# The per-tile gram product of a feature-interaction kernel, as three fp32r passes in place of one plain fp32 product

## The chip, the cores and the metric

The kernel runs on one core of one Trainium2 chip. The metric is device time in microseconds of one execution, from first to last instruction with what lies around it; the tables below give the median of several runs and one execution that the hardware profiler recorded. TensorE is called PE in the profile, and its weight loads PEld; VectorE is DVE, ScalarE is ACT, GpSimd is POOL, SyncE, which only issues transfers here, is SP.

## The reference, cut to what matters

```python
e = stack([tbl_f[ids[:, f]] for f in range(40)], axis=1)      # x0: [B=1024, M=40, D=16]
x = e
for k in (k0, k1, k2):                                        # each [128, H, 40]
    x = einsum('bhd,bmd,ohm->bod', x, e, k)
    outputs.append(sum(x, axis=-1))                           # [B, 128]
h = concatenate([outputs[0], outputs[1], outputs[2], dense_ctx], axis=1)
h = maximum(h @ W_top1 + b_top1, 0); h = maximum(h @ W_top2 + b_top2, 0)
y = h @ W_top3                                                # [1024, 1]
```

The third layer's result is only needed summed over d. So the kernel never forms the third layer's product: for each sample it makes the gram `sum_d x2[o, d] * x0[m, d]`, a 128 x 40 matrix, and one column more with `sum_d x2[o, d]`, and multiplies the grams with k2 later.

## The kernel before, in words

The batch is cut into 32 groups of 32 samples, a group into 4 tiles of 8 samples, so that 8 samples x 16 values of d fill the 128 partitions. A tile's second layer is ten chunks ("slots", 40 in a group) of four values of m. A chunk is three fp32r matmuls of 512 columns into one of five PSUM banks (`second_layer`, L407, L408, L411): x1 hi part with k1 hi, x1 hi with k1 lo, x1 lo with k1 hi. The string `KINDS` says who takes the bank: ACT multiplies it by x0 into one of several partial sums (`weight_chunk`, L547), or DVE multiplies and adds (`add_chunk`, L634). POOL adds ACT's partial sums (L346). DVE then folds what is left into x2 of the tile (`sum_tile`, L644), [128 partitions (b, d), 128 o].

The gram of a tile (`gram_of_tile`, L420) is one plain fp32 matmul: x2 is the stationary operand, and the moving operand has 8 x 41 = 328 columns. That operand is `blocks`: x0 transposed, laid out block-diagonally so that the columns of sample b are nonzero in the 16 partitions of sample b alone, with a column of ones for each sample. POOL zeroes `blocks` at the start (L362) and sets the ones (L367); for every group SP copies the 8 diagonal blocks from `x0t` by 8 DMAs (`load_blocks`, L260). `x0t` is made by PE transposes (L397) into the PSUM bank `x1_ps` and one ACT copy (`keep_x0t`, L536). ACT takes the gram from PSUM (`keep_gram`, L553).

Every engine's program is an order written out by hand. In PE's program the gram of tile j-2 stands after chunk 4 of tile j, the transposes of the next group after slot 3, and its first layer (`first_layer`, L387, plain fp32) after the slots in `P_SLOTS`. `sum_tile` of the tile before stands after DVE's chunk 4. After the last group PE runs the gram of tile 2, opens four products of the top layers with `open_h1` (L435, L436, eight plain fp32 matmuls), runs the gram of tile 3 and starts the third layer (L428). SP's program issues all DMAs but the gathers on one queue. At the start these are the constants, x0 of the first two groups, k2 and the weights of the top (L287 to L294), and then the blocks of group 0. After that, for each group g: ids of g+3, rows and x0 of g+2, blocks of g+1.

Of the kernel before, what the change touches and what calls it, by code (L numbers as in the profile page):

```python
# [26 lines left out]
B, M, D, O = 1024, 40, 16, 128  # L27
# [3 lines left out]
NG = B // GB  # L31
# [57 lines left out]
SUM_AT = 4  # L89
GRAM_AT = 4  # L90
X0T_SLOT = 3
LOOKUPS = [2, 4, 4]


# [37 lines left out]
def cin_tower(nc, ids, table_starts, tables, dense_t, k0_pairs, k0_swapped, k1_t, k2_t, w1_z, w1_dense, b1,  # L132
# [5 lines left out]
    with ExitStack() as ctx:  # L138
# [27 lines left out]
        x1_hi, x1_lo = sb("x1_hi", [O, 2, GN], f32r), sb("x1_lo", [O, 2, GN], f32r)  # L166
        x0t = sb("x0t", [128, 2, NT, M])
        sums = sb("sums", [128, 2, NSUM + NA, MC * O])
        x2 = sb("x2", [128, 2, O])
        blocks = sb("blocks", [128, 2, NT, TB, M1])  # L170

        gram = sb("gram", [O, M1, QB])
        z0 = sb("z0", [O, B])
# [38 lines left out]
        taken_vec, taken_sca = sem("taken_vec"), sem("taken_sca")  # L212
        terms_added = sem("terms_added")
        x2_summed = sem("x2_summed")
        gram_made, gram_kept = sem("gram_made"), sem("gram_kept")

        STORES = LP + WRAP // LM
# [13 lines left out]
        @block.sync  # L231
        def _(sp):
            def load_ids(g):
                if g > 1:
                    sp.wait_ge(idx_ready, g - 1)
                sp.dma_start(ids_sb[:, g % 2], ids[g:g + 1].rearrange("g p k -> (g p) k")
                             ).then_inc(ids_loaded[g % 2], 16)

            def load_x0(g):

                if g > 0:
                    sp.wait_ge(x1_made, g)
                sp.wait_ge(rows_stored[g % 2], dmas(g, STORES))
                at = slice(g * GB, (g + 1) * GB)
                row = x0_rows[0:M, at, :].rearrange("m b d -> m (b d)")
                sp.dma_start(xa[:, :], row.unsqueeze(1).to_broadcast([M, RC, GN])).then_inc(xa_loaded, 16)
                for c in range(NP):
                    r = x0_rows[RC * c:RC * c + M, at, :].rearrange("m b d -> m (b d)")
                    windows = bass.AP(r.tensor, r.offset, [r.ap[0], [r.ap[0][0], RC], r.ap[1]],
                                      runtime_checks=r.runtime_checks)  # L250
                    sp.dma_start(pairs[:, c, :], windows).then_inc(rot_loaded[c], 16)  # L251

            def load_blocks(g):

                sp.wait_ge(x0t_ready, g + 1)
                if g > 1:
                    sp.wait_ge(gram_made, (g - 1) * NT)
                for b in range(TB):
                    n = slice(b * D, (b + 1) * D)
                    sp.dma_start(blocks[n, g % 2, :, b, 0:M], x0t[n, g % 2]).then_inc(blocks_loaded[g % 2], 16)  # L260

            def store_rows(g):
                sp.wait_ge(gathered[g % 2], dmas(g, LM))
                at = slice(g * GB, (g + 1) * GB)
                for first in (0, M):
                    for part in range(LP if first == 0 else WRAP // LM):
                        m = first + part * LM
                        sp.dma_start(x0_rows[m:m + LM, at, :].rearrange("m b d -> b m d"),
                                     rows[part * GB:(part + 1) * GB, g % 2]).then_inc(rows_stored[g % 2], 16)

            load_ids(0)
            sp.dma_start(starts[:, :], table_starts).then_inc(starts_loaded, 16)
            load_ids(1)
            sp.dma_start(w0[:, :, :], k0_pairs).then_inc(w0_loaded, 16)
            sp.dma_start(w0_raw, k0_swapped.rearrange("p c o -> p (c o)")).then_inc(w0_loaded, 16)
            sp.dma_start(k1_raw, k1_t).then_inc(k1_loaded, 16)
            sp.dma_start(mask[:, :], block_mask).then_inc(small_loaded, 16)
            sp.wait_ge(zeroed, 3)
# [12 lines left out]
            sp.dma_start(w3_sb[:, :], w3).then_inc(late_loaded, 16)
            sp.dma_start(b1_sb[:, :], b1).then_inc(late_loaded, 16)
            sp.dma_start(b2_sb[:, :], b2).then_inc(late_loaded, 16)
            sp.dma_start(dense_sb[0:F_DENSE, :], dense_t[:, 0:QB]).then_inc(dense_loaded, 16)  # L294
            sp.wait_ge(blocks_set, 2)
            load_blocks(0)
            for g in range(NG):


                if g + 3 < NG:  # L300
                    load_ids(g + 3)
                if g + 2 < NG:
                    store_rows(g + 2)
                    load_x0(g + 2)
                if g + 1 < NG:
                    load_blocks(g + 1)
                if g > 0 and g % QG == 0:
                    wait_taken(sp, ("h1", g // QG - 1, NH1 - 1))
                    sp.dma_start(dense_sb[0:F_DENSE, :], dense_t[:, g // QG * QB:(g // QG + 1) * QB]
                                 ).then_inc(dense_loaded, 16)  # L310
            wait_taken(sp, ("out", NQ - 1, 0))
            sp.dma_start(out, y_sb[:, :]).then_inc(out_stored, 16)
            sp.wait_ge(out_stored, 16)

        @block.gpsimd
        def _(pool):
# [40 lines left out]
            for g in range(2):  # L357
                wait_idx(g)
                for k in range(LM):
                    gather(g, k)  # L360

            nc.gpsimd.memset(blocks[:, :, :, :, :].rearrange("n e j b m -> n (e j b m)"), 0.0  # L362
                             ).then_inc(blocks_zeroed, 1)
            pool.wait_ge(small_loaded, (1 + RC) * 16)
            pool.wait_ge(blocks_zeroed, 1)
            for e in range(2):
                nc.gpsimd.tensor_copy(blocks[:, e, :, :, M:M1],  # L367
                                      mask[:, :].unsqueeze(1).unsqueeze(3).to_broadcast([128, NT, TB, 1])
                                      ).then_inc(blocks_set, 1)
            set_idx(2)  # L370
# [7 lines left out]
        def _(pe):  # L378
# [34 lines left out]
            def gram_of_tile(g, j):  # L413
                k = g * NT + j
                if j == 0:
                    pe.wait_ge(blocks_loaded[g % 2], dmas(g, TB))
                if k > 0:
                    pe.wait_ge(gram_kept, k)
                pe.wait_ge(x2_summed, k + 1)
                nc.tensor.matmul(gram_ps[:, 0:TB * M1], x2[:, j % 2], blocks[:, g % 2, j].rearrange("n b m -> n (b m)"),  # L420
                                 start=True, stop=True).then_inc(gram_made, 1)

            def third_layer(q):
                wait_bank(("z2", q, 0))
# [93 lines left out]
        def _(act):  # L518
# [10 lines left out]
            def keep_x0t(g):  # L529

                act.wait_ge(x0t_made, g + 1)
                if g > 1:
                    wait_taken(act, ("y", g - 2, VEC[-1]))
                    act.wait_ge(blocks_loaded[g % 2], dmas(g - 2, TB))
                transposed = x1_ps[:, 0:NT * PR].rearrange("n (j m r) -> n j m r", j=NT, r=RC)
                nc.scalar.activation(x0t[:, g % 2], transposed[:, :, :, 0], ACT.Copy).then_inc(x0t_ready, 1)  # L536

            def weight_chunk(g, s):
# [6 lines left out]
                for r in range(MC):  # L545
                    o, m = slice(r * O, (r + 1) * O), c * MC + r
                    ins = nc.scalar.activation(weighted[:, o], y[:, o], ACT.Copy, scale=x0t[:, g % 2, j, m:m + 1])  # L547
                ins.then_inc(taken_sca, 1)

            def keep_gram(g, j):  # L550
                act.wait_ge(gram_made, g * NT + j + 1)
# [20 lines left out]
            def group(g):  # L572
                act.wait_ge(x0t_ready, g + 1)
                for s in range(NY):
# [4 lines left out]
                        keep_xa(g + 1)  # L579
                    if g + 1 < NG and s == X0T_SLOT:  # L580
                        keep_x0t(g + 1)
                    if c == GRAM_AT + 1:
                        if j > 1:
                            keep_gram(g, j - 2)
# [11 lines left out]
            round_x1(0)  # L596
            for g in range(NG):
                group(g)
            keep_gram(NG - 1, 2)
            keep_gram(NG - 1, 3)  # L600
            act.wait_ge(late_loaded, 7 * 16)
# [8 lines left out]
        def _(dve):  # L610
# [27 lines left out]
            def sum_tile(g, j):  # L638
                k = g * NT + j
                wait_taken(dve, ("y", g, slots_of("V", j)[-1]))  # L640
                dve.wait_ge(terms_added, k * NA + NA)
                if k > 1:
                    dve.wait_ge(gram_made, k - 1)
                nc.vector.tensor_reduce(x2[:, j % 2], sums[:, j % 2, 0:NSUM].rearrange("n s (r o) -> n o (s r)", o=O),  # L644
                                        AX.X, ALU.add).then_inc(x2_summed, 1)

            def group(g):
                dve.wait_ge(x0t_ready, g + 1)
                for s in VEC:
# [5 lines left out]
                        sum_tile(g - 1, NT - 1)  # L655
                    if g + 1 < NG and s in PAIR_SLOTS:
                        pair_products(g + 1, PAIR_SLOTS.index(s))
                    if g + 1 < NG and s == X1_SLOT_VEC:
                        low_x1(g + 1)
                    if g + 1 < NG and s == Z0_SLOT_VEC:  # L660
# [75 lines left out]
```

## Time and profile before

| | us |
|---|---|
| median of 3 runs | 1333.65 (1332.07 to 1334.53) |
| the profiled execution | 1334.78 |
| its span, first to last instruction | 1333.0 |
| PE busy | 1295.1 |
| DVE, ACT, POOL busy | 989.9, 938.5, 980.6 |

The profiled execution is 1.1 us above the median. Its time is 1.8 us more than its span. Busy time of PE is not time at its peak: matmuls overlap, and their ends are modelled, so what a matmul costs is read from the start of one to the start of the next.

### The profile page before, as it was taken

The page shows a single profiled execution, that of the slowest core. Times are in us where ns is not written, and L with a number is a line of the kernel's source. Part 1 is how long each engine was busy: PE and PEld are TensorE (multiplying, and loading weights), DVE is VectorE, ACT ScalarE, POOL GpSimd, SP SyncE. Part 2 cuts the span into 40 slices and gives each one's busy share as a digit, 9 for nine tenths or more (in the row PEclk, how much of TensorE's full clock was granted, in tenths as well). Part 3 has the DMA queues.
Part 4 walks back from the last instruction along what each step waited for, and adds up shares of the span by engine and source line. Part 5 has one row for each costly group of instructions (what it writes and reads, how often), then busy time and mean ns, then how long its engine had stood idle before and what let it go on. Part 6 is the DMA issues. An engine that isn't in the chain of part 4 may idle for free.

```text
span 1333.0 us, 19476 instructions
## 1 busy us (share of the span) xinstructions
PE 1295.1 (97%) x5200; PEld 968.8 (73%) x5200; DVE 989.9 (74%) x2469; ACT 938.5 (70%) x3330; POOL 980.6 (74%) x871
## 2 busy tenths in 40 slices
PE   1799999999999999999999999999999999999998
PEld 0577777777777777777787777777778777777777
DVE  3678888888628888888835888888882788888880
ACT  1577877777547787787736777778772777777781
POOL 7778888888628888888854888888882688888570
PEclk9999999999999999999999999999999999999999
DMA  5622222212211222222202212222220222221100
GB/s 171 190 68 68 69 68 62 51 49 52 65 40 32 67 69 69 69 68 69 67 4 68 58 45 49 60 66 69 68 69 5 65 69 69 68 63 46 31 1 1
DMA packets 135108, 81.10 MB, mean 61 GB/s; under 512 B 98325, under 2 KB 103509, under 8 KB 134742
## 3 DMA queue, kind: packets, MB, share of 16 engines
q1 hardware_dynamic: 124758, 77.22, 20.4%
q0 software_dynamic: 10240, 2.64, 2.3%
q8 instruction: 41, 0.67, 0.2%
q14 instruction: 69, 0.57, 0.1%
HBM read 73.24 MB, written 3.94 MB: 58 GB/s over the span
## 4 chain that ended last, share of the span: by engine, by line
PE 94%; POOL 2%; SPq 2%; DMA 1%; issue 1%; ACT 0%; DVE 0%; POOLq 0%
PE y_ps L407 22%; PE y_ps L408 22%; PE y_ps L411 22%; PE x_ps L387 14%; PE gram_ps L420 5%; PE y_ps L428 5%; POOL rows L329 2%; PE y_ps L448 1%; PE x_ps L397 1%; SPq L260 1%; PE y_ps L444 1%; PE y_ps L439 1%; DMA blocks<-x0t 1%; SPq L251 0%; PE y_ps L436 0%
## 5 line engine op out<-in xcount | busy, mean ns | idle before, releaser
L547 ACT ACTIVATE sums<-y_ps,x0t 128x128 f32<-128x128 f32 x3072 | 864.1, 388 | 262.8 <-PE y_ps L411 261.0
L346 POOL TENSOR_TENSOR sums<-sums 128x512 f32<-128x512 f32 x512 | 663.3, 1296 | 258.4 <-ACT sums L547 242.3
L634 DVE SCALAR_TENSOR_TENSOR sums<-y_ps,x0t,sums 128x128 f32<-128x128 f32 x2048 | 572.9, 343 | 280.5 <-PE y_ps L411 279.9
L407 PE MATMUL y_ps<-k_hi,x_hi 128*128 128x512 f32 x1280 | 615.4, 481 | 0.8 <-ACT x_hi L521 0.8
L411 PE MATMUL y_ps<-k_hi,x_lo 128*128 128x512 f32 x1280 | 507.4, 396 | 0.0
L408 PE MATMUL y_ps<-k_lo,x_hi 128*128 128x512 f32 x1280 | 507.3, 396 | 0.0
L329 POOL DMA_INDIRECT rows<-in_tables,idx x320 | 310.3, 970 | 59.5 <-issue 50.6
L407 PEld LDWEIGHTS y_ps<-k_hi,x_hi 128*128 128x128 f32 x1280 | 241.3, 189 | 102.9 <-issue 52.7
L408 PEld LDWEIGHTS y_ps<-k_lo,x_hi 128*128 128x128 f32 x1280 | 242.1, 189 | 100.5 <-issue 51.0
L411 PEld LDWEIGHTS y_ps<-k_hi,x_lo 128*128 128x128 f32 x1280 | 241.1, 188 | 57.9 <-DVE x_lo L619 0.4
L644 DVE TENSOR_REDUCE x<-sums 128x128 f32<-128x1024 f32 x128 | 255.5, 1996 | 1.6 <-issue 1.3
L387 PE MATMUL x_ps<-pairs,w 120*128 120x512 f32 x448 | 231.0, 598 | 1.2 <-DVE pairs L615 1.1
L615 DVE TENSOR_TENSOR pairs<-pairs,xa_ps 120x512 f32<-120x512 f32 x224 | 151.9, 678 | 12.7 <-DMA pairs<-x_rows 9.1
L387 PEld LDWEIGHTS x_ps<-pairs,w 120*128 120x128 f32 x448 | 85.7, 192 | 30.5 <-DVE pairs L615 3.1
L420 PE MATMUL gram_ps<-blocks,x 128*128 128x328 f32 x256 | 92.4, 442 | 4.2 <-DMA blocks<-x0t 3.5
L428 PE MATMUL y_ps<-gram,k_sb 128*128 128x256 f32 x320 | 69.8, 380 | 0.6 <-ACT gram L553 0.6
L428 PEld LDWEIGHTS y_ps<-gram,k_sb 128*128 128x128 f32 x320 | 60.8, 190 | 10.5 <-issue 2.6
L553 ACT ACTIVATE gram<-gram_ps 128x328 f32<-128x328 f32 x128 | 58.9, 460 | 4.4 <-PE gram_ps L420 4.4
L420 PEld LDWEIGHTS gram_ps<-blocks,x 128*128 128x128 f32 x256 | 48.5, 190 | 16.3 <-DMA blocks<-x0t 4.0
L561 ACT ACTIVATE z<-y_ps 128x256 f32<-128x256 f32 x4 | 1.5, 384 | 68.8 <-PE y_ps L428 68.8
L397 PE MATMUL x_ps<-ident,xa 120*128 120x120 f32 x128 | 18.9, 270 | 28.9 <-DMA xa<-x_rows 28.9
L397 PEld LDWEIGHTS x_ps<-ident,xa 120*128 120x128 f32 x128 | 15.7, 142 | 33.4 <-issue 29.3
(37 smaller groups left out, 226.1 us busy)
## 6 DMA issues: line engine op xcount, KB each, us to landing
pairs<-x_rows SPq DMA_DIRECT2D x224, 240.0 KB
xa<-x_rows SPq DMA_DIRECT2D x32, 240.0 KB
rows<-in_tables,idx POOLq DMA_INDIRECT x320
blocks<-x0t SPq DMA_DIRECT2D x256, 10.0 KB
x_rows<-rows SPq DMA_DIRECT2D x192, 20.0 KB, 1.7
gram<-in_k_t SPq DMA_DIRECT2D x1, 2560.0 KB, 11.6
k_sb<-in_k_t SPq DMA_DIRECT2D x1, 2560.0 KB
w_sb<-in_w_z SPq DMA_DIRECT2D x1, 768.0 KB
```

Source lines behind the costliest of these rows:

```text
L329: nc.gpsimd.indirect_dma_start(rows[:, g % 2, k], None, tables, bass.IndirectOffsetOnAxis(ap=idx[:, g % 2, k:k + 1], axis=0)).then_inc(gat ...
L346: nc.gpsimd.tensor_tensor(sums[:, j % 2, 1], sums[:, j % 2, 1], sums[:, j % 2, place(s)], ALU.add).then_inc(terms_added, 1)
L387: ins = nc.tensor.matmul(x1_ps[:, :], w0[:, c, :], pairs[:, c, :], start=c == 0, stop=c == NP - 1)
L407: nc.tensor.matmul(ps[:, :], x1_hi[:, g % 2, n], k1_hi[:, k], start=True, stop=False)
L408: nc.tensor.matmul(ps[:, :], x1_hi[:, g % 2, n], k1_lo[:, k], start=False, stop=False)
L411: nc.tensor.matmul(ps[:, :], x1_lo[:, g % 2, n], k1_hi[:, k], start=False, stop=True).then_inc(made, 1)
L420: nc.tensor.matmul(gram_ps[:, 0:TB * M1], x2[:, j % 2], blocks[:, g % 2, j].rearrange("n b m -> n (b m)"), start=True, stop=True).then_inc ...
L428: ins = nc.tensor.matmul(zp, k2_sb[:, m, :], gram[:, m, :], start=m == 0, stop=m == M - 1)
L547: ins = nc.scalar.activation(weighted[:, o], y[:, o], ACT.Copy, scale=x0t[:, g % 2, j, m:m + 1])
L615: nc.vector.tensor_tensor(pairs[:, c, :], pairs[:, c, :], xa_ps[0:PR, :], ALU.mult).then_inc(pairs_ready, 1)
L634: ins = nc.vector.scalar_tensor_tensor(acc[:, o], y[:, o], x0t[:, g % 2, j, m:m + 1], acc[:, o], ALU.mult, ALU.add)
L644: nc.vector.tensor_reduce(x2[:, j % 2], sums[:, j % 2, 0:NSUM].rearrange("n s (r o) -> n o (s r)", o=O), AX.X, ALU.add).then_inc(x2_summed, 1)
```

## The change

x2 and x0t are each split into a hi part, rounded to fp32r by an ACT copy, and a lo part, the difference, made by DVE. The gram of a tile becomes three fp32r matmuls into the same PSUM bank: x2 hi with blocks hi, x2 hi with blocks lo, x2 lo with blocks hi. There are now two sets of diagonal blocks, so SP issues 16 DMAs for a group and POOL zeroes two arrays. `sum_tile` no longer waits for an earlier gram; `round_x2` does.

```diff
+X2_HI_AT, X2_LO_AT = 6, 9
+X0T_LO_SLOT = 7
...
             def load_blocks(g):
-                sp.wait_ge(x0t_ready, g + 1)
+                sp.wait_ge(x0t_hi_ready, g + 1)
+                sp.wait_ge(x0t_lo_ready, g + 1)
                 if g > 1:
                     sp.wait_ge(gram_made, (g - 1) * NT)
                 for b in range(TB):
                     n = slice(b * D, (b + 1) * D)
-                    sp.dma_start(blocks[n, g % 2, :, b, 0:M], x0t[n, g % 2]).then_inc(blocks_loaded[g % 2], 16)
+                    sp.dma_start(blocks_hi[n, g % 2, :, b, 0:M].bitcast(f32), x0t_hi[n, g % 2].bitcast(f32)).then_inc(blocks_loaded[g % 2], 16)
+                    sp.dma_start(blocks_lo[n, g % 2, :, b, 0:M].bitcast(f32), x0t_lo[n, g % 2].bitcast(f32)).then_inc(blocks_loaded[g % 2], 16)
...
-            nc.gpsimd.memset(blocks[:, :, :, :, :].rearrange("n e j b m -> n (e j b m)"), 0.0
-                             ).then_inc(blocks_zeroed, 1)
+            for blocks in (blocks_hi, blocks_lo):
+                nc.gpsimd.memset(blocks[:, :, :, :, :].bitcast(f32).rearrange("n e j b m -> n (e j b m)"), 0.0
+                                 ).then_inc(blocks_zeroed, 1)
...
             def gram_of_tile(g, j):
...
-                pe.wait_ge(x2_summed, k + 1)
-                nc.tensor.matmul(gram_ps[:, 0:TB * M1], x2[:, j % 2], blocks[:, g % 2, j].rearrange("n b m -> n (b m)"),
-                                 start=True, stop=True).then_inc(gram_made, 1)
+                pe.wait_ge(x2_hi_ready, k + 1)
+                pe.wait_ge(x2_lo_ready, k + 1)
+                ps = gram_ps[:, 0:TB * M1]
+                hi = blocks_hi[:, g % 2, j].rearrange("n b m -> n (b m)")
+                lo = blocks_lo[:, g % 2, j].rearrange("n b m -> n (b m)")
+                nc.tensor.matmul(ps, x2_hi[:, j % 2], hi, start=True, stop=False)
+                nc.tensor.matmul(ps, x2_hi[:, j % 2], lo, start=False, stop=False)
+                nc.tensor.matmul(ps, x2_lo[:, j % 2], hi, start=False, stop=True).then_inc(gram_made, 1)
...
+                nc.scalar.activation(x0t_hi[:, g % 2], transposed[:, :, :, 0], ACT.Copy).then_inc(x0t_hi_ready, 1)
                 nc.scalar.activation(x0t[:, g % 2], transposed[:, :, :, 0], ACT.Copy).then_inc(x0t_ready, 1)
...
+            def round_x2(g, j):
+                k = g * NT + j
+                act.wait_ge(x2_summed, k + 1)
+                if k > 1:
+                    act.wait_ge(gram_made, k - 1)
+                nc.scalar.activation(x2_hi[:, j % 2], x2[:, j % 2], ACT.Copy).then_inc(x2_hi_ready, 1)
...
+            round_x2(NG - 1, NT - 1)
             keep_gram(NG - 1, 2)
             keep_gram(NG - 1, 3)
...
-                if k > 1:
-                    dve.wait_ge(gram_made, k - 1)
...
+            def low_x2(g, j):
+                dve.wait_ge(x2_hi_ready, g * NT + j + 1)
+                nc.vector.tensor_tensor(x2_lo[:, j % 2], x2[:, j % 2], x2_hi[:, j % 2].bitcast(f32), ALU.subtract
+                                        ).then_inc(x2_lo_ready, 1)
+
+            def low_x0t(g):
+                dve.wait_ge(x0t_hi_ready, g + 1)
+                dve.wait_ge(x0t_ready, g + 1)
+                nc.vector.tensor_tensor(x0t_lo[:, g % 2], x0t[:, g % 2], x0t_hi[:, g % 2].bitcast(f32), ALU.subtract
+                                        ).then_inc(x0t_lo_ready, 1)
```

`round_x2` of a tile stands in ACT's program after chunk 6 of the next tile, `low_x2` in DVE's after chunk 9, and `low_x0t` of the next group after slot 7.

On PE, around a gram in the last group; `x_lo` and `x_hi` of `gram_ps` are the parts of x2, those of `y_ps` the parts of x1. Before:

```order
L411 MATMUL y_ps<-k_hi,x_lo 128x512
L420 MATMUL gram_ps<-blocks,x 128x328 [waits x2_summed,gram_kept]
L407 MATMUL y_ps<-k_hi,x_hi 128x512 [waits taken_sca]
L408 MATMUL y_ps<-k_lo,x_hi 128x512
L411 MATMUL y_ps<-k_hi,x_lo 128x512
```

The same place in the change:

```order
L421 MATMUL y_ps<-k_hi,x_lo 128x512
L434 MATMUL gram_ps<-blocks_hi,x_hi 128x328 [waits x2_lo_ready,x2_hi_ready,gram_kept]
L435 MATMUL gram_ps<-blocks_lo,x_hi 128x328
L436 MATMUL gram_ps<-blocks_hi,x_lo 128x328
L417 MATMUL y_ps<-k_hi,x_hi 128x512 [waits taken_sca]
L418 MATMUL y_ps<-k_lo,x_hi 128x512
```

One plain fp32 matmul has become three fp32r ones at the same place, and the wait for x2 a wait for both of its parts.

On SP, the blocks of group 0 behind the last constants, and what follows them. Before:

```order
L293 DMA b_sb<-in_b 128x2
L294 DMA dense_sb<-in_dense_t 16x256
L260 DMA blocks<-x0t 16x4x40 [waits x0t_ready,blocks_set]
L260 DMA blocks<-x0t 16x4x40 x7
L236 DMA ids_sb<-in_ids 128x10 [waits idx_ready]
L268 DMA x_rows<-rows 32x10x16 [waits gathered0]
```

In the change, where the pair of L268 and L269 comes eight times:

```order
L302 DMA b_sb<-in_b 128x2
L303 DMA dense_sb<-in_dense_t 16x256
L268 DMA blocks_hi<-x0t_hi 16x4x40 [waits x0t_lo_ready,x0t_hi_ready,blocks_set]
L269 DMA blocks_lo<-x0t_lo 16x4x40
...
L243 DMA ids_sb<-in_ids 128x10 [waits idx_ready]
L277 DMA x_rows<-rows 32x10x16 [waits gathered0]
```

Eight more issues stand between the constants and the ids of group 3.

On ACT, the end of its program, where the gram of the last tile is awaited. Before:

```order
L547 ACTIVATE sums<-y_ps,x0t 128x128 [waits made]
L547 ACTIVATE sums<-y_ps,x0t 128x128 x3
L553 ACTIVATE gram<-gram_ps 128x41x8 [waits gram_made] x2
L561 ACTIVATE z<-y_ps 128x256 [waits made,late_loaded]
L563 ACTIVATE h<-y_ps,b_sb 128x256 [waits made] x4
```

In the change:

```order
L571 ACTIVATE x_hi<-x 128x128 [waits gram_made,x2_summed]
L563 ACTIVATE sums<-y_ps,x0t 128x128 [waits made]
L563 ACTIVATE sums<-y_ps,x0t 128x128 x3
L571 ACTIVATE x_hi<-x 128x128 [waits gram_made,x2_summed]
L576 ACTIVATE gram<-gram_ps 128x41x8 [waits gram_made] x2
L584 ACTIVATE z<-y_ps 128x256 [waits made,late_loaded]
```

The rounding of the last x2 now stands ahead of the keeping of the last two grams.

## Rows read from the trace of the kernel before

**Rows 1.** The page: busy time by engine, and the chain that ended last by line.

```profile
PE 1295.1 (97%) x5200; PEld 968.8 (73%) x5200; DVE 989.9 (74%) x2469; ACT 938.5 (70%) x3330; POOL 980.6 (74%) x871
...
PE y_ps L407 22%; PE y_ps L408 22%; PE y_ps L411 22%; PE x_ps L387 14%; PE gram_ps L420 5%; PE y_ps L428 5%; POOL rows L329 2%; PE y_ps L448 1%; PE x_ps L397 1%; SPq L260 1%; PE y_ps L444 1%; PE y_ps L439 1%; DMA blocks<-x0t 1%; SPq L251 0%; PE y_ps L436 0%
```

**Rows 2.** Waits (engine, line, waited for: us in total, times, longest).

```profile
PE gram_ps L420 <- DMA blocks<-x0t: 3.5, 1, 3.5
PEld y_ps L407 <- ACT sums L547: 1.3, 3, 0.4
```

**Rows 3.** Instruction groups by line (operands, shapes, count, busy us, mean ns).

```profile
L420 PE MATMUL gram_ps<-blocks,x 128*128 128x328 f32 x256 | 92.4, 442 | 4.2 <-DMA blocks<-x0t 3.5 <-DVE x L644 0.6
```

**Rows 4.** Timeline around one gram (start us, us, engine, line, operands).

```profile
1234.85 0.57 PE L397 MATMUL x_ps<-ident,xa 120*128 120x120 f32 x4
...
1235.16 0.19 PEld L407 LDWEIGHTS y_ps<-k_hi,x_hi 128*128 128x128 f32 x1
...
1235.27 0.19 PEld L408 LDWEIGHTS y_ps<-k_lo,x_hi 128*128 128x128 f32 x1
1235.50 0.40 PE L408 MATMUL y_ps<-k_lo,x_hi 128*128 128x512 f32 x1
...
1235.73 0.40 PE L411 MATMUL y_ps<-k_hi,x_lo 128*128 128x512 f32 x1
...
1235.97 0.72 PE L420 MATMUL gram_ps<-blocks,x 128*128 128x328 f32 x2
...
1236.53 0.19 PEld L408 LDWEIGHTS y_ps<-k_lo,x_hi 128*128 128x128 f32 x1
```

**Rows 5.** The chain that ended last, 59 to 67 us.

```profile
59.09 0.60 SPq L260
...
59.73 6.68 DMA blocks<-x0t
```

**Rows 6.** Timeline of SP's queue, 51 to 85 us.

```profile
51.53 8.79 SPq L260 DMA_DIRECT2D blocks<-x0t  x8
...
67.04 2.86 SPq L268 DMA_DIRECT2D x_rows<-rows  x6
...
79.07 5.86 SPq L260 DMA_DIRECT2D blocks<-x0t  x8
```

**Rows 7.** Stretch 66 to 72 us (busy by engine, granted clock, DMA share, GB/s).

```profile
66.00:72.00 6.00, 5.55 (x16) 3.44 (x16) 0.20 (x1) 1.66 (x7) 0.38 (x1) 0.72 0.20 21
```

**Rows 8.** Timelines of DVE and ACT, 150 to 158 us.

```profile
150.96 1.13 DVE L634 SCALAR_TENSOR_TENSOR sums<-y_ps,x0t,sums 128x128 f32<-128x128 f32 x4 [0.28 <-PE y_ps L411]
152.00 2.02 DVE L644 TENSOR_REDUCE x<-sums 128x128 f32<-128x1024 f32 x1
...
153.49 4.43 ACT L547 ACTIVATE sums<-y_ps,x0t 128x128 f32<-128x128 f32 x16
```

**Rows 9.** Timeline of the first 45 us: POOL, ACT and DVE.

```profile
27.37 0.30 ACT L536 ACTIVATE x0t<-x_ps 128x160 f32<-128x160 f32 x1 [0.58 <-PE x_ps L397]
...
27.60 0.69 DVE L615 TENSOR_TENSOR pairs<-pairs,xa_ps 120x512 f32<-120x512 f32 x1 [2.95 <-DMA pairs<-x_rows]
...
32.95 2.30 POOL L362 MEMSET blocks<- 128x2624 f32 x1
...
44.95 1.30 POOL L346 TENSOR_TENSOR sums<-sums 128x512 f32<-128x512 f32 x1 [6.43 <-ACT sums L547]
```

**Rows 10.** Timeline of the tail, 1299 to 1305 us.

```profile
1299.90 0.60 DVE L634 SCALAR_TENSOR_TENSOR sums<-y_ps,x0t,sums 128x128 f32<-128x128 f32 x2
...
1301.79 1.90 DVE L644 TENSOR_REDUCE x<-sums 128x128 f32<-128x1024 f32 x1 [1.29 <-issue]
...
1302.60 0.59 PE L436 MATMUL y_ps<-dense_sb,w1d_sb 128*128 128x256 f32 x2
...
1303.84 0.79 PE L420 MATMUL gram_ps<-blocks,x 128*128 128x328 f32 x2 [0.64 <-DVE x L644]
...
1304.66 0.44 ACT L553 ACTIVATE gram<-gram_ps 128x328 f32<-128x328 f32 x1 [4.38 <-PE gram_ps L420]
```

More of the change, by code:

```diff
@@ L168, in cin_tower @@
         sums = sb("sums", [128, 2, NSUM + NA, MC * O])
+        x0t_hi, x0t_lo = sb("x0t_hi", [128, 2, NT, M], f32r), sb("x0t_lo", [128, 2, NT, M], f32r)
         x2 = sb("x2", [128, 2, O])
-        blocks = sb("blocks", [128, 2, NT, TB, M1])
+        x2_hi, x2_lo = sb("x2_hi", [128, 2, O], f32r), sb("x2_lo", [128, 2, O], f32r)
+        blocks_hi = sb("blocks_hi", [128, 2, NT, TB, M1], f32r)
+        blocks_lo = sb("blocks_lo", [128, 2, NT, TB, M1], f32r)
         gram = sb("gram", [O, M1, QB])
@@ L214, in cin_tower @@
         x2_summed = sem("x2_summed")
+        x2_hi_ready, x2_lo_ready = sem("x2_hi_ready"), sem("x2_lo_ready")
+        x0t_hi_ready, x0t_lo_ready = sem("x0t_hi_ready"), sem("x0t_lo_ready")
         gram_made, gram_kept = sem("gram_made"), sem("gram_kept")
@@ L360, in _ @@
                     gather(g, k)
-            nc.gpsimd.memset(blocks[:, :, :, :, :].rearrange("n e j b m -> n (e j b m)"), 0.0
-                             ).then_inc(blocks_zeroed, 1)
+            for blocks in (blocks_hi, blocks_lo):
+                nc.gpsimd.memset(blocks[:, :, :, :, :].bitcast(f32).rearrange("n e j b m -> n (e j b m)"), 0.0
+                                 ).then_inc(blocks_zeroed, 1)
             pool.wait_ge(small_loaded, (1 + RC) * 16)
-            pool.wait_ge(blocks_zeroed, 1)
+            pool.wait_ge(blocks_zeroed, 2)
             for e in range(2):
-                nc.gpsimd.tensor_copy(blocks[:, e, :, :, M:M1],
+                nc.gpsimd.tensor_copy(blocks_hi[:, e, :, :, M:M1],
                                       mask[:, :].unsqueeze(1).unsqueeze(3).to_broadcast([128, NT, TB, 1])
@@ L415, in gram_of_tile @@
                 if j == 0:
-                    pe.wait_ge(blocks_loaded[g % 2], dmas(g, TB))
+                    pe.wait_ge(blocks_loaded[g % 2], dmas(g, 2 * TB))
                 if k > 0:
                     pe.wait_ge(gram_kept, k)
-                pe.wait_ge(x2_summed, k + 1)
-                nc.tensor.matmul(gram_ps[:, 0:TB * M1], x2[:, j % 2], blocks[:, g % 2, j].rearrange("n b m -> n (b m)"),
-                                 start=True, stop=True).then_inc(gram_made, 1)
+                pe.wait_ge(x2_hi_ready, k + 1)
[6 more added lines that the diff above has]
+                nc.tensor.matmul(ps, x2_lo[:, j % 2], hi, start=False, stop=True).then_inc(gram_made, 1)
             def third_layer(q):
@@ L533, in keep_x0t @@
                     wait_taken(act, ("y", g - 2, VEC[-1]))
-                    act.wait_ge(blocks_loaded[g % 2], dmas(g - 2, TB))
+                    act.wait_ge(blocks_loaded[g % 2], dmas(g - 2, 2 * TB))
                 transposed = x1_ps[:, 0:NT * PR].rearrange("n (j m r) -> n j m r", j=NT, r=RC)
+                nc.scalar.activation(x0t_hi[:, g % 2], transposed[:, :, :, 0], ACT.Copy).then_inc(x0t_hi_ready, 1)
                 nc.scalar.activation(x0t[:, g % 2], transposed[:, :, :, 0], ACT.Copy).then_inc(x0t_ready, 1)
@@ L581, in group @@
                         keep_x0t(g + 1)
+                    if c == X2_HI_AT and j > 0:
+                        round_x2(g, j - 1)
+                    elif c == X2_HI_AT and g > 0:
+                        round_x2(g - 1, NT - 1)
                     if c == GRAM_AT + 1:
@@ L657, in group @@
                         pair_products(g + 1, PAIR_SLOTS.index(s))
+                    if c == X2_LO_AT and j > 0:
+                        low_x2(g, j - 1)
+                    elif c == X2_LO_AT and g > 0:
+                        low_x2(g - 1, NT - 1)
+                    if g + 1 < NG and s == X0T_LO_SLOT:
+                        low_x0t(g + 1)
                     if g + 1 < NG and s == X1_SLOT_VEC:
@@ L675, in _ @@
             sum_x1(0)
+            low_x0t(0)
             for g in range(NG):
@@ L678, in _ @@
             sum_tile(NG - 1, NT - 1)
+            low_x2(NG - 1, NT - 1)
 def kernel(**inputs):
```

## Prediction

> **What bounds the kernel now.** I read the page first. PE is busy for 97% of the span, and the chain that ended last is PE's own instructions almost throughout: the three lines of the second layer at 22% each, the first layer at 14%, the gram at 5% [rows 1]. Then the waits: what PE's side waited for inside the steady stretch is next to nothing, 1.3 us in three waits of a weight load for a bank that ACT had yet to empty, against one wait of 3.5 us at the start, when the first gram waits for the DMA of its blocks [rows 2]. So from there to the tail a microsecond taken off PE's own queue is a microsecond off the run, and one added is one added, as long as DVE (74%), ACT (70%) and POOL (74%) still keep up. Last I read timelines: one gram in the steady state, the first gram with SP's queue, and the tail, because the change touches those three places differently.
>
> **The passes of a gram.** Busy times overlap, so I use starts. The gram is recorded as two instructions, 256 for 128 tiles [rows 3]. It starts at 1235.97, and the second-layer matmul behind it has begun streaming when the next weight load is let in, at 1236.53: 0.56 us [rows 4]. The 328 columns four times at 2.4 GHz, the granted clock here, are 0.547; I take 0.555. For fp32r the same place has 512 columns: L408 starts at 1235.50, L411 at 1235.73, the gram at 1235.97, so two passes take 0.47, 0.235 each [rows 4]. 512 columns at 2.4 GHz are 0.2133, which leaves 0.0215 that plain fp32 does not show. No row has an fp32r pass of 328 columns, so it must be bounded:
>
> - without the remainder: 328 / 2.4 GHz = 0.1367, three passes 0.41, 0.145 less than now;
> - remainder in proportion to columns: 0.235 x 328 / 512 = 0.1505, three passes 0.452, 0.103 less;
> - remainder fixed per pass: 0.158, three passes 0.474, 0.081 less;
> - each pass as long as a weight load is recorded, 0.19 [rows 4]: 0.57, 0.015 more;
> - each pass as long as with 512 columns: 0.705, 0.15 more.
>
> The fourth is bounded away by a row: behind the four short transposes the weight load of L407 begins at 1235.16 and that of L408 at 1235.27, 0.11 later, though each is recorded at 0.19 [rows 4]. So 128 columns of fp32r weights can be in place in 0.11, and the stream of 0.137 should hide that. I take the fixed remainder, because a swap of weights comes once per pass whatever its columns. Then 128 grams x 0.081 = **10.4 us off**; the ends are 18.6 off and 19.2 on.
>
> The Trainium skill, "TensorE: Matmul & The Clock Gate", section "Back-to-back issue gap", gives N / 2.4 + 2.5 ns between warm matmuls, hence 0.216 for 512 columns; the row of this case shows 0.235, so the measurement decides for the value above. By the page's figure alone three passes would be an estimated 0.418 and the 128 grams 17.6 us shorter.
>
> **The first gram.** PE stands still for 3.5 us until the blocks land at 59.73 + 6.68 = 66.41 [rows 2, 5], so PE wanted them near 62.9. SP issued eight from 51.53 to 60.32 [rows 6]; where nothing blocked it, one took 0.60 and the next followed 0.64 later [rows 5]. Eight more at 0.64 end the issue at 65.44. If the additional ones land within the lag of those before, nothing is added; if the last again lands 6.68 after its own issue begins (64.8), that is 71.5, 5.1 later. The lag of 6.68 was made by k2 and the top weights ahead in the queue, which the later eight find partly gone, so I take the middle, **2.6 us on**. That wait is nowhere covered: the chain runs through it. The mean granted clock of 66 to 72 is 0.72 [rows 7], that is some 3.4 us at 1.2 GHz after PE had stood still, at a cost of 1.7. I leave this as it is, with 1.7 either way.
>
> **Later groups on SP.** The 16 issues take twice 5.86, so SP is ready for the ids near 91 instead of 85 [rows 6], while a group lasts some 40 us (1295 / 32). The blocks of group 1 are used after the 24 slots of its first tiles, past 100 us. Behind them on the queue stand the ids, rows and x0 of later groups. At the first one, the rows at 67.04 become issuable just after the shifted blocks and ids end (65.44 + 0.6): hidden, but with 1 us to spare; if that cover went, x0 of group 2 would come later by the excess, and it isn't needed before the next group.
>
> **Copies and subtractions.** ACT gets 128 copies of 128 columns and 32 of 160; a neighbour of 128 columns costs 4.43 / 16 = 0.28 [rows 8], one of 160 costs 0.30 [rows 9]: 45 us on an engine that is idle for 390 [rows 1]. DVE gets as many subtractions; at 1.13 / 4 = 0.28 [rows 8] also 45 us, against 340 idle. What hides them is not spread evenly: from 150.96 on DVE runs without a pause through a reduce, and ACT takes 16 pieces from 153.49 on in one run [rows 8]. In that stretch the five banks are the cover, and PE has no wait there now. A bank that came late by 0.3 to 0.6 could cost that much once in a group, 32 x 0.3 = 10 us at most; the rows of before show no such wait and I put 0. SP waits for the lo part of x0t, made at slot 7, but stands in its queue behind x0 of the group after next, which comes later: 0.
>
> **The start.** POOL zeroes a second array, 2.30 more; it then idles 6.43 until ACT's first sums [rows 9]. The added copy ahead of x0t moves it from 27.67 to 27.97, and PE's next matmul also waits for the products of DVE that end at 28.29 [rows 9]. Both 0.
>
> **The tail.** DVE's last chunk ends at 1300.50 [rows 10], and the lo part of tile 2's x2 now stands behind it, so its gram starts after 1300.9 instead of about 1299.0. The eight matmuls of `open_h1` follow it and now end near 1304.8 instead of 1303.19 (1302.60 + 0.59). Beside that, x2 of the last tile is ready at 1303.69 (1301.79 + 1.90); ACT rounds it (0.3 to 0.4 with the wait), and must then keep the gram of tile 2, 0.44, before PE may write the bank again: 1304.7. The two paths agree; the last gram starts near 1304.8 instead of 1303.84. It is 0.08 shorter, which is counted above: **0.9 us on**.
>
> **Sum.** -10.4 + 2.6 + 0.9 = -6.9 us. The profiled execution of 1334.78 would be 1327.9, and the median 1333.65 would be 1326.8, 0.5% less. A measurement of this kernel can tell about 0.2% (2.7 us) from no change.
>
> **Rivals.**
>
> 1. fp32r at the column rate: the remainder goes with the columns, or isn't there. For it: plain fp32 needs no remainder at the same swap of weights. Against: all 3840 fp32r passes of the second layer are in the same rhythm. Sum: -13.2 or -18.6 + 3.5, that is 1324.0 or 1318.6. Chance 0.20. The page's figure named above would give an estimated 1319.5.
> 2. Weights bound the short pass (the other side): a stationary operand of 4-byte values must be there before each pass, and 0.137 of streaming no longer covers it. For it: the load is recorded at 0.19 [rows 4], and plain fp32 used two loads per gram, now three. Against: the 0.11 between two loads. At 0.19 a pass the change costs 1.9 + 3.5 = 5.4, 1339.0; from (0.555 - 3.5 / 128) / 3 = 0.176 a pass on, the kernel is slower than before. Chance 0.13.
> 3. The gain is given back: the first gram waits at the upper end (5.1, with 1.7 more of low clock), or banks come late by the added copies and subtractions on ACT and DVE. From 7.7 us of such losses against the 3.5 assumed, the result is within the noise: 1331 to 1336. For it: the unbroken runs of DVE and ACT. Against: PE's 1.3 us of waits. Chance 0.12.
>
> The forecast has 0.55. So faster has 0.75, the same 0.12, slower 0.13. The forecast's own range is 1323 to 1330; to leave out no more than 2 in 10 I go down to 1319 (rival 1) and up to 1335 (rival 3, and the start of rival 2).
>
> **What would show it.** The gram's three lines should start 0.158 apart, and 0.47 lie from the first to the next weight load of the second layer. The wait of the first gram for its blocks should be near 6 us. The last gram should start 1 us later relative to the last reduce. PE's waits for banks should stay under 3 us in all. The prediction is wrong if the passes come 0.19 apart or more, or if a new wait for banks of some 0.1 us appears in every group.

## The result and the profile after

The changed kernel takes 1329.29 us in the median (1326.49 to 1330.26, 7 runs) against 1333.65 (1332.07 to 1335.34, 7 runs): ratio 0.9964, 95% interval 0.9952 to 0.9975. That is 4.4 us less; 6.9 were forecast, in a range of 1319 to 1335. The profiled execution took 1329.74, its span is 1327.8, 5.2 less than before.

The page of the changed kernel first: busy time, the chain that ended last by line, and three groups of its instructions (line, operands, shapes, count | busy us, mean ns | idle before).

```profile
PE 1287.5 (97%) x5328; PEld 979.8 (74%) x5328; DVE 1073.1 (81%) x2629; ACT 969.3 (73%) x3490; POOL 988.8 (74%) x872
...
PE y_ps L417 22%; PE y_ps L418 22%; PE y_ps L421 22%; PE x_ps L397 14%; PE y_ps L443 5%; POOL rows L338 2%; PE gram_ps L434 1%; PE gram_ps L436 1%; PE gram_ps L435 1%; DVE sums L662 1%; PE y_ps L463 1%; PE x_ps L407 1%; PE y_ps L450 1%; PE y_ps L451 1%; SPq L268 1%
...
L675 DVE TENSOR_TENSOR x_lo<-x,x_hi 128x128 fp32r<-128x128 f32 x128 | 97.2, 759 | 0.4 <-ACT x_hi L571 0.4
L571 ACT ACTIVATE x_hi<-x 128x128 fp32r<-128x128 f32 x128 | 46.2, 361 | 3.7 <-DVE x L670 3.6
L434 PE MATMUL gram_ps<-blocks_hi,x_hi 128*128 128x328 f32 x128 | 40.7, 318 | 5.8 <-DMA blocks_lo<-x0t_lo 3.0 <-DVE x_lo L675 2.8
```

PE still bounds the kernel [rows 1]. The gram's share of the chain fell from 5% to three times 1%. The row of L434 names the blocks again and a wait of 2.8 us for the lo part of x2; before, the wait for x2 was 0.6 [rows 3]. DVE's subtraction L675 has a mean of 0.76 us.

One gram of the steady state in the timeline (start us, us, engine, line), the counterpart of [rows 4]:

```profile
1284.79 0.39 PE L421 MATMUL y_ps<-k_hi,x_lo 128*128 128x512 f32 x1
...
1285.02 0.31 PE L434 MATMUL gram_ps<-blocks_hi,x_hi 128*128 128x328 f32 x1
...
1285.17 0.31 PE L435 MATMUL gram_ps<-blocks_lo,x_hi 128*128 128x328 f32 x1
...
1285.32 0.31 PE L436 MATMUL gram_ps<-blocks_hi,x_lo 128*128 128x328 f32 x1
...
1285.47 0.39 PE L417 MATMUL y_ps<-k_hi,x_hi 128*128 128x512 f32 x1
```

The starts lie 0.15 apart, so a gram takes 0.45 where it took 0.555. The chain at the first gram, the counterpart of [rows 5]:

```profile
65.14 3.34 DMA blocks_lo<-x0t_lo
68.48 0.04 issue
68.52 0.42 PE gram_ps L434
```

The blocks land at 68.48, 2.1 later than before. And the tail, the counterpart of [rows 10], with two stretches after it (us; busy of PE, PEld, DVE, ACT, POOL; granted clock, DMA share, GB/s):

```profile
1287.65 3.99 POOL L355 TENSOR_TENSOR sums<-sums 128x512 f32<-128x512 f32 x3 [0.54 <-ACT sums L563]
...
1290.62 1.17 DVE L675 TENSOR_TENSOR x_lo<-x,x_hi 128x128 fp32r<-128x128 f32 x1
...
1291.94 0.61 PE L434 MATMUL gram_ps<-blocks_hi,x_hi 128*128 128x328 f32 x1 [2.80 <-DVE x_lo L675]
...
1298.64 0.50 PE L434 MATMUL gram_ps<-blocks_hi,x_hi 128*128 128x328 f32 x1
```

```profile
1289.00:1292.00 3.00, 0.20 (x2) 0.09 (x1) 2.96 (x9) 1.11 (x5) 2.53 (x2) 0.85 0.00 0
1292.00:1298.00 6.00, 6.00 (x16) 4.97 (x17) 1.96 (x2) 0.64 (x2) 0.00 (x0) 0.51 0.00 0
```

The gram of tile 2 of the last group stands still for 2.80 us. PE has next to nothing else from 1289 to 1292, then the granted clock is 0.51, 1.2 GHz, for six microseconds, and the eight matmuls of `open_h1` run at half speed. The last gram starts at 1298.64 behind them.

**Where the 5.2 us of span come from.** Three stretches are cut by two grams. The gram of tile 2 of the last group was due at 1299.03 before (one row of the timeline of before):

```profile
1299.03 0.71 PE L420 MATMUL gram_ps<-blocks,x 128*128 128x328 f32 x2
```

and at 1291.94 - 2.80 = 1289.14 after.

| stretch | before | after | difference | forecast |
|---|---|---|---|---|
| to the first gram | 66.45 | 68.52 | +2.1 | +2.6 |
| first gram to the due time of the gram of tile 2, 126 grams | 1232.6 | 1220.6 | -12.0 | -10.4 for 128 |
| from there to the end of the span | 34.0 | 38.7 | +4.7 | +0.9 |

### The profile page after: what moved, and what is told of

It is laid out like the page before. It is cut to its first block, busy times and chain, and to the rows that moved or that the text cites. A ratio compares the mean times of both kernels' runs of the same rounds, so it can differ in the third digit from the quotient of the medians.

```text
span 1327.8 us, 20499 instructions
## 1 busy us (share of the span) xinstructions
PE 1287.5 (97%) x5328; PEld 979.8 (74%) x5328; DVE 1073.1 (81%) x2629; ACT 969.3 (73%) x3490; POOL 988.8 (74%) x872
## 4 chain that ended last, share of the span: by engine, by line
PE 93%; SPq 2%; POOL 2%; DVE 2%; issue 1%; DMA 1%; ACT 0%
PE y_ps L417 22%; PE y_ps L418 22%; PE y_ps L421 22%; PE x_ps L397 14%; PE y_ps L443 5%; POOL rows L338 2%; PE gram_ps L434 1%; PE gram_ps L436 1%; PE gram_ps L435 1%; DVE sums L662 1%; PE y_ps L463 1%; PE x_ps L407 1%; PE y_ps L450 1%; PE y_ps L451 1%; SPq L268 1%
## 5 line engine op out<-in xcount | busy, mean ns | idle before, releaser
L417 PE MATMUL y_ps<-k_hi,x_hi 128*128 128x512 f32 x1280 | 599.8, 469 | 0.8 <-ACT x_hi L536 0.8
L338 POOL DMA_INDIRECT rows<-in_tables,idx x320 | 315.8, 987 | 59.0 <-issue 48.5
L397 PEld LDWEIGHTS x_ps<-pairs,w 120*128 120x128 f32 x448 | 82.7, 191 | 20.4 <-DVE pairs L643 4.7
L675 DVE TENSOR_TENSOR x_lo<-x,x_hi 128x128 fp32r<-128x128 f32 x128 | 97.2, 759 | 0.4 <-ACT x_hi L571 0.4
L443 PEld LDWEIGHTS y_ps<-gram,k_sb 128*128 128x128 f32 x320 | 60.7, 190 | 10.4 <-issue 2.3
L571 ACT ACTIVATE x_hi<-x 128x128 fp32r<-128x128 f32 x128 | 46.2, 361 | 3.7 <-DVE x L670 3.6
L434 PE MATMUL gram_ps<-blocks_hi,x_hi 128*128 128x328 f32 x128 | 40.7, 318 | 5.8 <-DMA blocks_lo<-x0t_lo 3.0
```

Of the source, the lines that this page charges most:

```text
L338: nc.gpsimd.indirect_dma_start(rows[:, g % 2, k], None, tables, bass.IndirectOffsetOnAxis(ap=idx[:, g % 2, k:k + 1], axis=0)).then_inc(gat ...
L397: ins = nc.tensor.matmul(x1_ps[:, :], w0[:, c, :], pairs[:, c, :], start=c == 0, stop=c == NP - 1)
L417: nc.tensor.matmul(ps[:, :], x1_hi[:, g % 2, n], k1_hi[:, k], start=True, stop=False)
L443: ins = nc.tensor.matmul(zp, k2_sb[:, m, :], gram[:, m, :], start=m == 0, stop=m == M - 1)
L675: nc.vector.tensor_tensor(x2_lo[:, j % 2], x2[:, j % 2], x2_hi[:, j % 2].bitcast(f32), ALU.subtract).then_inc(x2_lo_ready, 1)
```

## The experiments

Each runs beside the kernel before, whose median on that chip was 1333.8 to 1333.9; line numbers are of the run's own kernel.

### The tail, by order on PE

```diff
-            gram_of_tile(NG - 1, 2)
             for o in range(NH1):
                 open_h1(NQ - 1, o)
+            gram_of_tile(NG - 1, 2)
             gram_of_tile(NG - 1, 3)
```

Expected: 

> One edit to the changed kernel: after the last group PE opens the four top-layer products before the gram of tile 2 instead of after it. Theory (the tail loses 4.9 us because that gram stands still for 2.8 us for the lo part of x2, and the matmuls behind it then run some 6 us at 1.2 GHz): the wait falls under 0.5 us, the granted clock stays at 2.4 GHz up to the third layer or drops for no more than one short stretch, the last gram starts some 6 us after the last slot's instead of 10.4, time about 1325 (-4). Rival 1 (the clock drops there for a reason of its own): the wait goes, the low stretch stays, time about 1327.5. Rival 2 (the tail is bound by POOL's last sums and the chain reduce, round, subtract, so that PE's order is of no account): same time, 1329.

Measured: 1326.35 us, ratio 0.9942 (0.9928 to 0.9956). Its timeline and one stretch, with columns as above:

```profile
1290.85 0.50 PE L434 MATMUL gram_ps<-blocks_hi,x_hi 128*128 128x328 f32 x1
...
1293.03 0.39 PE L434 MATMUL gram_ps<-blocks_hi,x_hi 128*128 128x328 f32 x1 [1.37 <-ACT gram L576]
```

```profile
1287.00:1294.00 7.00, 5.35 (x25) 4.14 (x24) 5.47 (x12) 2.55 (x10) 3.04 (x3) 1.00 0.00 0
```

The gram of tile 2 no longer waits, the clock stays at 2.4 GHz, and the last gram comes at 1293.03 instead of 1298.64. It now waits 1.37 us for ACT to keep the gram of tile 2, the order of ACT's last rows that the prediction had named. Against the change the time fell by 2.9 instead of 4. The profiled span is 5.7 shorter, but this profile is of the fastest of six runs (1324.0 to 1328.2) and that of the change of one of its slowest (1326.5 to 1330.3). Wait and low clock both went with PE's order, so the order makes the larger part of the tail's loss; the 1.37 us are left.

### What makes the subtraction slow

```diff
-                nc.vector.tensor_tensor(x2_lo[:, j % 2], x2[:, j % 2], x2_hi[:, j % 2].bitcast(f32), ALU.subtract
-                                        ).then_inc(x2_lo_ready, 1)
+                with nc.allow_low_precision(reason="one input"):
+                    nc.vector.tensor_reduce(x2_lo[:, j % 2], x2[:, j % 2].unsqueeze(2), AX.X, ALU.add
+                                            ).then_inc(x2_lo_ready, 1)
```

Expected: 

> The subtraction that makes the lo part of x2 is replaced by a DVE reduce over an axis of one element, which reads x2 alone (the lo part is then a copy of x2, so that part of the computation is left out). Theory (a DVE instruction with two inputs in SBUF is held until POOL's running addition ends): the line falls from a mean of 0.76 us to under 0.35 whatever POOL does, the gram of tile 2 in the last group waits about 1.9 us instead of 2.8, steady state of PE as it is, time 0.9 less, or up to 4 less if the clock then holds. Rival 1 (any DVE instruction from SBUF to SBUF at this place is that slow): the line stays near 0.7. Rival 2 (the longer subtraction costs PE time in every group): more than 4 us less, and PE's groups shorter than 36.35 us.

Measured: 1325.15 us, ratio 0.9934 (0.992 to 0.9948). First the line's group in this run, then the gram of tile 2 in its tail, and its clock there:

```profile
L676 DVE TENSOR_REDUCE x_lo<-x 128x128 fp32r<-128x128 f32 x128 | 35.0, 274 | 0.4 <-ACT x_hi L571 0.4
```

```profile
1289.40 0.39 PE L434 MATMUL gram_ps<-blocks_hi,x_hi 128*128 128x328 f32 x1 [1.75 <-DVE x_lo L676]
```

```profile
1287.00:1294.00 7.00, 5.24 (x25) 4.12 (x23) 4.43 (x11) 2.26 (x9) 3.01 (x3) 1.00 0.01 2
```

With one input in SBUF the line takes 0.274, with two 0.759. The instruction is another one too, so this alone does not name the cause; in the changed kernel the timelines of DVE and POOL show what the subtraction is held by:

```profile
641.21 0.79 DVE L675 TENSOR_TENSOR x_lo<-x,x_hi 128x128 fp32r<-128x128 f32 x1
...
650.65 0.91 DVE L675 TENSOR_TENSOR x_lo<-x,x_hi 128x128 fp32r<-128x128 f32 x1
```

```profile
640.56 1.29 POOL L355 TENSOR_TENSOR sums<-sums 128x512 f32<-128x512 f32 x1
...
650.13 1.29 POOL L355 TENSOR_TENSOR sums<-sums 128x512 f32<-128x512 f32 x1 [0.30 <-ACT sums L563]
```

POOL's additions end at 641.85 and 651.42, the subtractions at 642.00 and 651.56: 0.15 and 0.14 later, though they began at different points of the addition. Of all 128 subtractions, 119 took 0.51 us or more, and each of these ended 0.14 to 0.17 after an addition; the other nine took 0.28 to 0.33, among them the last of the run, after POOL's last addition, with 0.29. The Trainium skill, "SBUF — State Buffer", section "SBUF: two separate sides", says that a DVE operation with two SBUF inputs and a GpSimd operation that reads SBUF cannot hold the shared port pair together, and that the later one waits for the whole instruction of the other. The trace agrees, with these numbers. The wait in the tail fell by 1.05 us, the wait of the gram ended with the clock still at 2.4 GHz, and the time fell by 4.1: more than the wait alone, as the first theory allowed if the clock held. Rival 2 would put the gain into every group, but from the first gram to the due time of the gram of tile 2 this kernel takes 1220.2 us, the change 1220.6.

### The start, by order on SP

```diff
+            sp.wait_ge(blocks_set, 2)
+            load_blocks(0)
             sp.dma_start(k2_sb[:, :, :], k2_t).then_inc(late_loaded, 16)
 ...
-            sp.wait_ge(blocks_set, 2)
-            load_blocks(0)
             for g in range(NG):
```

Expected: 

> The 16 DMAs of the blocks of group 0 are issued ahead of k2 and the weights of the top instead of behind them. Theory (the first gram waits for its blocks because they stand in the queue behind 3.9 MB of constants): its wait of 3.0 us goes, and with it the stretch at 1.2 GHz that follows; 3 to 5 us less, about 1325. Rival 1 (16 issues take 10 us wherever they stand, and the wait moves to ids, rows and x0 of group 2): PE waits for x0 of group 2 instead, same time. Rival 2 (the constants are late for the first use of k2): a wait near 350 us, slower.

Measured: 1322.69 us, ratio 0.9913 (0.9898 to 0.9928), 6.6 less than the change. The first gram in its timeline has no wait before it:

```profile
64.30 0.39 PE L421 MATMUL y_ps<-k_hi,x_lo 128*128 128x512 f32 x1
64.53 0.31 PE L434 MATMUL gram_ps<-blocks_hi,x_hi 128*128 128x328 f32 x1
64.68 0.31 PE L435 MATMUL gram_ps<-blocks_lo,x_hi 128*128 128x328 f32 x1
```

It starts 4.0 earlier than in the change and runs at once at 0.15 a pass, without a wait, and the granted clock from 66 to 72 is 1.00 where it was 0.72 before [rows 7]. It is 6.6 us where 3 to 5 were expected. The two profiled spans differ by 7.5: 4.0 up to the first gram, 2.2 from there to the gram of tile 2, where the change ran 3.4 us at 1.2 GHz after its wait, and 1.3 in the tail, where the low stretch was shorter than in the change's profile (the last gram starts 5.5 after the one of tile 2, at 1291.16 and 1285.70, against 6.7). No wait for x0 of group 2 or for k2 came in its place.

The same edit on the kernel before, whose 8 DMAs then stand ahead of k2:

Expected: 

> The kernel before, with only its 8 DMAs of the blocks of group 0 moved ahead of k2 and the weights of the top. Theory (its first gram waited 3.5 us for the same reason, and ran at 1.2 GHz after it): 3.5 + 1.7 = 5 us less than before, about 1328.7; then the change against this kernel is worth what it is without the start. Rival (the gain of moving them comes from the change's 16 DMAs alone): under 2 us, 1332.

Measured: 1331.91 us (11 runs), ratio 0.9978 (0.9969 to 0.9987): 1.9 us, in the rival's range and not 5; the rival's reason is not shown by that. The profile has two things: no wait of the first gram for its blocks, but a second layer that begins late. Its first second-layer matmul, and under it that of the kernel before:

```profile
39.61 0.47 PE L407 MATMUL y_ps<-k_hi,x_hi 128*128 128x512 f32 x1 [0.78 <-ACT x_hi L521]
```

```profile
37.49 0.47 PE L407 MATMUL y_ps<-k_hi,x_hi 128*128 128x512 f32 x1 [0.78 <-ACT x_hi L521]
```

Up to there SP's program is the same in both; the ids of the first group had come 1.3 us later, and the gathers with them. Its span is 2.8 less, so the edit would have given 4.9 in this one profile if the late start is counted out. A late start is not peculiar to this program: among the ten kernels profiled here the second layer begins between 37.5 and 39.6 us, at 39.37 in the plain-gram kernel below and at 38.06 in the change, which have the same program up to there. PE gets to the first gram, its wait left out, between 62.9 and 66.1 us, and the profile of the kernel before is the earliest of the ten. Its wait of 3.5 us is thus no typical one, and the median run may have had less to gain; that this makes 1.9 of 5 is not shown.

### The added work without the gain

```diff
-                nc.tensor.matmul(ps, x2_hi[:, j % 2], hi, start=True, stop=False)
-                nc.tensor.matmul(ps, x2_hi[:, j % 2], lo, start=False, stop=False)
-                nc.tensor.matmul(ps, x2_lo[:, j % 2], hi, start=False, stop=True).then_inc(gram_made, 1)
+                nc.tensor.matmul(ps, x2[:, j % 2], hi.bitcast(f32), start=True, stop=True).then_inc(gram_made, 1)
```

Expected: 

> Everything of the change is kept (roundings, subtractions, both sets of blocks, all waits), but the gram is again one plain fp32 matmul, x2 with the hi part of the blocks; the product with the lo part of the blocks is left out. Theory (three fp32r passes are 0.097 us shorter than the plain one, and all else of the change only costs): 128 x 0.097 = 12.4 us above the changed kernel, about 1341.5, and 8 us above the kernel before. Rival 1 (the added work is free, the passes gain only the measured 4.4): 1333.6. Rival 2 (the added work slows the steady state too, so the passes gain more than 0.097): above 1345.

Measured: 1341.01 us, ratio 1.0046 (1.0031 to 1.0062), 11.7 above the change and 7.1 above the kernel before. The due gram of tile 2 in its tail:

```profile
1304.09 0.79 PE L434 MATMUL gram_ps<-blocks_hi,x 128*128 128x328 f32 x2 [2.79 <-DVE x_lo L673]
```

The same wait of 2.8 us is there with a plain fp32 gram, so it comes from the added work, not from the passes. Rival 1, that the added work is free, falls: by the medians it costs about 7 us, and the passes give back about 12. By the profile, whose span is 5.9 longer than before, the cost lies at the two ends: 1.1 up to the first gram (67.54 for 66.45), 3.6 from the due time of the gram of tile 2 on, and 1.2 between them (1233.8 for 1232.6). Of this last part the clock explains an estimated 1.1: behind the first gram PE ran 5.2 us at 1.2 GHz, before 3.0.

### How long a pass takes

Two kernels cut the passes into pieces with their own weight loads; all columns are computed. The first into halves of 164:

```diff
+                for h in range(2):
+                    at = slice(h * TB * M1 // 2, (h + 1) * TB * M1 // 2)
+                    nc.tensor.matmul(ps[:, at], x2_hi[:, j % 2], hi[:, at], start=True, stop=False)
+                    nc.tensor.matmul(ps[:, at], x2_hi[:, j % 2], lo[:, at], start=False, stop=False)
+                    ins = nc.tensor.matmul(ps[:, at], x2_lo[:, j % 2], hi[:, at], start=False, stop=True)
+                ins.then_inc(gram_made, 1)
```

Expected: 

> Each of the three fp32r passes of 328 columns is cut into two of 164, so a gram is six matmuls with six weight loads, and all columns are still computed. Theory (a pass costs its columns at 0.46 ns each as long as the next weights are in place sooner, and weights of 128 columns take 0.11 us): the starts lie 0.11 apart, a gram takes 0.66, 0.2 more than the 0.455 of the change, 128 x 0.2 = 26 us slower, about 1355. Rival 1 (columns alone count): 0.076 apart, no change of time. Rival 2 (a fixed 0.0215 per pass beside the columns at 2.4 GHz, weights hidden): 0.09 apart, 0.54 a gram, 11 us slower.

Measured, one run: 1354.55 us, 25.3 above the change. The weight loads of one gram:

```profile
509.40 0.19 PEld L437 LDWEIGHTS gram_ps<-blocks_lo,x_hi 128*128 128x128 f32 x1
...
509.51 0.19 PEld L438 LDWEIGHTS gram_ps<-blocks_hi,x_lo 128*128 128x128 f32 x1
...
509.62 0.19 PEld L436 LDWEIGHTS gram_ps<-blocks_hi,x_hi 128*128 128x128 f32 x1
...
509.73 0.19 PEld L437 LDWEIGHTS gram_ps<-blocks_lo,x_hi 128*128 128x128 f32 x1
```

They lie 0.11 apart, although 164 columns need 0.07 at 2.4 GHz: here the weights bind, at 0.11 and not at the 0.19 that each is recorded with, unless a pass has a fixed least time of its own. The second kernel has

```diff
-                for h in range(2):
-                    at = slice(h * TB * M1 // 2, (h + 1) * TB * M1 // 2)
+                for at in (slice(0, 256), slice(256, TB * M1)):
```

Expected: 

> The passes are cut into 256 and 72 columns, three of each. Theory (columns at 0.46 ns, floor of 0.11 by the weights): 0.117 to 0.12 apart for 256 columns and 0.11 for 72, a gram 0.68 to 0.69, some 29 us slower than the change. Rival 1 (fixed remainder): 0.128 for 256 and 0.0515 for 72. Rival 2 (weights never bind): 0.118 and 0.033, a gram as long as in the change.

Measured, one run: 1356.07 us, 26.8 above the change.

```profile
509.55 0.28 PE L435 MATMUL gram_ps<-blocks_hi,x_hi 128*128 128x256 f32 x1
...
509.67 0.27 PE L436 MATMUL gram_ps<-blocks_lo,x_hi 128*128 128x256 f32 x1
...
509.78 0.28 PE L437 MATMUL gram_ps<-blocks_hi,x_lo 128*128 128x256 f32 x1
...
509.90 0.20 PE L435 MATMUL gram_ps<-blocks_hi,x_hi 128*128 128x72 f32 x1
...
509.93 0.28 PE L436 MATMUL gram_ps<-blocks_lo,x_hi 128*128 128x72 f32 x1
```

256 columns take 0.117 each (0.35 for three), 0.457 ns a column; 328 take 0.150, also 0.457; 512 take 0.235, 0.459 [rows 4]. The fixed remainder would have asked for 0.128 at 256. The first pass of 72 columns is followed after 0.03, so a pass has no least time of 0.11; the loads behind it begin at 509.91, 510.01 and 510.12, again 0.10 to 0.11 apart. So fp32r costs its columns at 0.46 ns, and not less than 0.11 for a fresh load of 128 weights.

### Both orders together

The edits of the tail and of the start, on the changed kernel.

Expected: 

> Both edits of order on the changed kernel: the blocks of group 0 issued ahead of the constants, and the four top-layer products opened ahead of the gram of tile 2 at the end. If start and tail are separate losses they add up: 1329.3 - 6.6 (start alone gave 1322.7) - 3 (tail alone gave 1326.35) = about 1319.5. Rival: the tail's loss is smaller where the low clock already was shorter (as in the run with the start alone), so only some 1.5 to 2 more than the start alone, 1321.

Measured: 1319.25 us (1318.73 to 1319.58), ratio 0.9883 (0.9868 to 0.9898). The two losses were separate and add up. Against the kernel before with the same edit of the start (1331.91) it is 12.7 us, about what 128 shorter grams are worth; but that kernel has neither the added work at the tail nor the new order there, so the agreement is a net of several terms. In its four runs it also scatters least of all these kernels.

## Why the prediction was right or wrong

**PE as the bound, the passes' sign and the first gram** came as forecast. A shorter gram came off the run nearly one for one: 12.0 us over 126 grams, 0.095 each. Between the two kernels with the edit of the start, where neither has a low clock behind the first gram, it is 12.6 (1231.0 and 1218.4), 0.100 each. Weights did not bind at 328 columns, and the row of 0.11 between two loads that had spoken against that rival is also what the halves show. The blocks landed 2.1 later, with 2.6 forecast. The wait itself was 3.0, not near 6, because PE reached that place at 65.5, before at 62.9; that lies within the scatter of the starts shown above.

**The remainder of a pass** was the first step that missed. "I take the fixed remainder, because a swap of weights comes once per pass": it goes with the columns, 0.150 a pass instead of 0.158, and the term is 12.0 instead of 10.4. That was rival 1's case for this term. By the warm issue gap of an isolated matmul in the Trainium skill, "TensorE: Matmul & The Clock Gate", section "Back-to-back issue gap", a pass would be an estimated 0.139; the rows show 0.150.

**The tail** was the second and larger one: 0.9 forecast, 4.7 measured. The order was read rightly, the gram of tile 2 behind DVE's last chunk and ACT's rounding ahead of the keeping. Its price was not. "DVE gets as many subtractions; at 1.13 / 4 = 0.28" took the price from an instruction that has one input in PSUM; with both in SBUF it waits for POOL's addition, 0.76 in the mean and 1.17 in the tail. So the gram started at 1291.94, 2.80 late, not about 1.9. And the low clock that I had reckoned with at the start was not asked for at the tail, though the prediction moved a new wait of PE into it. By the timelines some six microseconds then ran at half speed, 3 us. The kernel with one input in its place shows that both parts go together: a wait of 1.75 and no low clock.

**The added work in the steady state** costs PE next to nothing, as forecast, but not as the text said it would show. The waits view of the changed kernel has

```profile
PEld y_ps L417 <- ACT sums L563: 15.8, 63, 0.4
```

15.8 us of waits for banks, where under 3 were named. They are 0.25 each and come twice in nearly every group, so what the prediction named as a sign of being wrong, "a new wait for banks of some 0.1 us" in every group, did appear. It was a poor sign: these are waits of weight loads, none stands at PE's matmuls, and the gain of 0.095 a gram against 0.105 in the rows leaves about 1 us for them and all else. Nor do they come from the added work: the plain-gram kernel has all of it, and 1.6 us in four such waits. DVE went from 74% to 81% busy without harm in that stretch.

The misses offset each other only in part: -1.6 by the passes, -0.5 at the first gram, +3.8 in the tail. In sum that is 1.7, the step from 6.9 forecast to 5.2 of span; between the medians it is 2.5. That the time still lies well within the range owes something to luck: the pass that was priced too long paid for part of the tail.

## What to carry to other kernels

Where PE bounds a kernel and has its weights in time, replacing a plain fp32 product by three fp32r passes saves about a fifth of its time (0.45 for 0.555 here). Below some 240 columns (0.11 / 0.46 ns) the weight loads begin to take that back; if the plain product costs its columns at the rate seen here, nothing would be left near 195 (0.33 us at 0.555 / 328 a column), an estimate that no run tried. Price an added instruction from one with its operands in the same memories, and look at what else runs then. Look for the cost of a change in the two ends: here the added work was hidden almost whole for 1220 us, and cost time where PE ran out of other work; two changes of order, which move no work, gave back 10 us.

## What the runs showed of the hardware

- A DVE subtraction with two inputs in SBUF ended 0.14 to 0.17 us after POOL's running addition in 119 of 128 cases; without POOL the last one took 0.29.
- PE's clock in the tail: after a wait of 2.8 us the granted clock was 0.51 in the next six microseconds, and in the start-order and the plain-gram kernel, which have the same wait, it was at 1.2 GHz for some 3.4; after 1.75 us in the kernel with one input it stayed at 1.00. In the best kernel, which waits 1.37 us and soon after 0.6, it also fell for a while:

```profile
1282.00:1290.00 8.00, 6.00 (x25) 4.88 (x24) 4.38 (x7) 1.64 (x6) 2.01 (x2) 0.87 0.01 2
```

The tail-order kernel has the same two waits and stayed at 1.00, so the length of the waits alone does not decide it; what does was not tried.
- A weight load that is recorded with 0.19 us can follow the one before after 0.11.
